# Diagonal blocks of a mixing layer as full squares, stored by channel

**Profile.** How to read it: one execution, slowest core, us unless ns; L and a number is a source line. 1 busy time by engine, 2 the same in 40 slices (tenths; PEclk the granted TensorE clock), 3 DMA queues, 4 the chain that set the end, 5 groups by cost and what they waited for, 6 DMA issues and landing times.

```text
span 3335.6 us, 30618 instructions
## 1 busy us (share of the span) xinstructions
PE 1945.0 (58%) x5594; PEld 709.2 (21%) x5594; DVE 1706.1 (51%) x2150; ACT 1252.4 (38%) x2840; POOL 1436.4 (43%) x2340
## 2 busy tenths in 40 slices
PE   6666666576555656645565656656656564454434
PEld 0000000122222222212222222222222222222222
DVE  7777777565444545544544545545545543223331
ACT  4666566523223333323323323333333333223222
POOL 0000000027656667757675666666766764000011
PEclk7666766777777777778787878887778787677666
DMA  9999999979999999999999999899999999777787
GB/s 405 421 422 421 422 421 422 348 148 232 193 203 240 232 222 238 229 194 234 221 214 234 236 215 237 218 229 232 245 239 224 233 204 220 134 140 128 124 132 100
DMA packets 570167, 817.20 MB, mean 245 GB/s; under 512 B 173582, under 2 KB 476686, under 8 KB 537230
## 3 DMA queue, kind: packets, MB, share of 16 engines
q1 hardware_dynamic: 195856, 409.30, 38.2%
q0 software_dynamic: 183808, 248.99, 32.5%
q10 hardware_dynamic: 190334, 157.36, 25.0%
HBM read 545.59 MB, written 268.44 MB: 244 GB/s over the span
## 4 chain that ended last, share of the span: by engine, by line
DMA 37%; issue 25%; ACT 14%; PE 13%; ACTq 7%; POOL 2%; POOLq 1%; SPq 0%; DVE 0%; DVEq 0%
DMA mixed_in<-in_x 13%; DMA out<-result 13%; DMA turned<-in_x 11%; PE psum L592 10%; ACT result L505 7%; ACTq L286 6%; ACT mixed_in L435 6%; PE psum L598 2%; POOL out L363 2%; ACTq L282 1%; POOLq L363 1%; ACT mixed_in L430 0%; PE psum L575 0%; PE psum L573 0%; ACT result L432 0%
## 5 line engine op out<-in xcount | busy, mean ns | idle before, releaser
L592 PE MATMUL psum<-mixed_in,mix 128*128 128x512 f32 (+3 forms) x2304 | 1267.2, 706 | 1127.5 <-DMA mixed_in<-in_x 603.5
L363 POOL DMA_DIRECT2D out<-result x1792 | 1116.6, 624 | 1218.3 <-ACT result L505 1007.0
L505 ACT ACTIVATE result<-psum,per_row_now 128x256 f32<-128x256 f32 (+3 forms) x2304 | 827.7, 470 | 1690.1 <-issue 1068.9
L787 DVE STREAM_TRANSPOSE turned<-result 64x2048 f32<-64x2048 f32 x224 | 515.9, 2303 | 1035.7 <-ACT result L505 689.2
L592 PEld LDWEIGHTS psum<-mixed_in,mix 128*128 128x128 f32 x2304 | 535.7, 246 | 1752.3 <-issue 1702.1
L688 DVE STREAM_TRANSPOSE mixed_in<-turned 64x2048 f32<-64x2048 f32 (+3 forms) x288 | 613.1, 2129 | 8.9 <-PE psum L598 1.6
L538 PE MATMUL psum<-turned,result 128*32 128x512 f32 x2048 | 425.4, 920 | 216.2 <-DMA turned<-in_x 216.2
L642 DVE BATCH_NORM_STATS2 result<-turned 128x6 f32<-128x512 f32 x640 | 394.7, 679 | 0.0
L367 POOL DMA_DIRECT2D out<-turned x448 | 263.7, 589 | 189.2 <-issue 155.3
L598 PE MATMUL psum<-along_now,spread 96*128 96x512 bf16 (+3 forms) x1152 | 281.6, 368 | 0.0
L430 ACT ACTIVATE mixed_in<-turned 128x2048 bf16<-128x2048 f32 x96 | 183.4, 1910 | 230.1 <-DMA turned<-in_x 230.1
(11 more groups left out here) (96 smaller groups left out, 150.6 us busy)
## 6 DMA issues: line engine op xcount, KB each, us to landing
turned<-in_x SPq DMA_DIRECT2D x256, 1024.0 KB, 14.2
turned<-in_x SPq DMA_DIRECT2D x480, 256.0 KB, 18.0
mixed_in<-in_x ACTq DMA_DIRECT2D x472, 256.0 KB, 12.6
out<-result POOLq DMA_DIRECT2D x1792, 64.0 KB, 10.0
out<-turned POOLq DMA_DIRECT2D x448, 256.0 KB, 11.4
out<-result ACTq DMA_DIRECT2D x32, 256.0 KB, 9.9
turned<-in_x SPq DMA_DIRECT2D x32, 192.0 KB, 14.0
mixed_in<-in_x ACTq DMA_DIRECT2D x32, 192.0 KB, 11.4
```

The source lines that it names most:

```text
L363: pool.dma_start(rows.rearrange("m q s -> q m s"), slot.rearrange("p (m s) -> p m s", s=B)).then_inc(direct_stored[kk % 2], 16)
L505: one = nc.scalar.activation(result[:, lo + c0:lo + B], banks[:, m, c0:], ACT.Identity, bias=per_row_now[:, par, k * M_UNIT + m:k * M_UNIT ...
L592: nc.tensor.matmul(banks[j], mix[:, :], mixed_flat[:, lo:lo + BANK].rearrange("p (m s) -> p m s", s=B)[:, :, c0:], start=True, stop=False, ...
L787: return v.transpose(unit_strips(LOWER, par, k, 0), unit_side(result, LOWER, k, 0).rearrange("p m (b s) -> p m b s", s=32))
```

**Starting point.**

| what | value |
|---|---|
| median of 3 runs | 3331.1 us (3326.3 to 3331.19) |
| profiled execution, its own time | 3337.23 us |
| span of the profile | 3335.6 us |
| busy in the span: PE, DVE, ACT, POOL | 58%, 51%, 38%, 43% |
| DMA share and GB/s, 1660 to 2620 us (pair blocks) | 1.00, 229 |
| DMA share and GB/s, 2860 to 3100 us (diagonal blocks) | 0.74, 130 |
| DMA share and GB/s, 3100 to 3336 us (diagonal blocks) | 0.78, 120 |

**Reference program.**

```python
def reference(x, weights, bias):           # x: (1, 16, 2048, 2048), float32
    g = _gn(x)                             # 8 groups of 2 channels
    y  = einsum('bcij,co->boij', g, W8)    # the pixel itself
    y += einsum('bcij,co->boji', g, W6)    # the mirror pixel
    y += (terms of row, column, diagonal and total means, and on the diagonal)
    return x + y + sum(bias)
```

**Modification.** All 256 x 256 pixels of a diagonal block are computed from full rows and full strips, so nothing is turned back. Strips are loaded one channel per transfer, and the rows are stored by GpSimd in 16 transfers per piece, as for the pair blocks, in place of ScalarE's four. The lines that mask and add the diagonal term stay.

```diff
-        def first_col(diag, kk):
-            return kk * ROWS_PIECE if diag else 0
...
-            def load_strips(at_block, par, diag):
-                if not diag:
-                    for c in range(C):
-                        sp.dma_start(channel_side(UPPER, par, c), channel_dram(x, at_block, c)).then_inc(turned_loaded[par], 16)
-                    return
-                for b in range(SB):
-                    w = strip_width(diag, b, 1)
-                    for h in range(2):
-                        sp.dma_start(strip_side(UPPER, par, b, h, w), turned_dram(x, at_block, b, h, w)).then_inc(turned_loaded[par], 16)
+            def load_strips(at_block, par):
+                for c in range(C):
+                    sp.dma_start(channel_side(UPPER, par, c), channel_dram(x, at_block, c)).then_inc(turned_loaded[par], 16)
...
-            def diagonal_block_stores(p, par):
+            def diagonal_block_stores(p):
                 here = place(pool, p, True)
-                pool.wait_ge(taken, p * UNITS + (UNITS - 2 + FREE))
-                store_strips(here, par, range(SB), True)
+                for kk in range(PIECES):
+                    pool.wait_ge(taken, p * UNITS + (2 * kk + 2 + FREE))
+                    store_piece(here, kk)
...
             def evacuate_block(p, par, diag=False, next_diag=False, last=False):
...
                     for m in range(M_UNIT):
-                        lo, c0 = unit_cols(k) + m * B, first_col(diag, k // 2)
-                        one = nc.scalar.activation(result[:, lo + c0:lo + B], banks[:, m, c0:], ACT.Identity,
+                        lo = unit_cols(k) + m * B
+                        one = nc.scalar.activation(result[:, lo:lo + B], banks[:, m, :], ACT.Identity,
                                                    bias=per_row_now[:, par, k * M_UNIT + m:k * M_UNIT + m + 1])
                     one.then_inc(evacuated, 1)
-                    if diag and k % 2 == 0:
-                        if k > 0:
-                            store_diagonal_piece(p, k // 2 - 1)
-                        elif not first_diag:
-                            store_diagonal_piece(p - 1, PIECES - 1)
...
-            def finish_block(p, par, stored, diag=False, next_diag=False, last=False):
+            def finish_block(p, par, stored):
                 for k in range(UNITS):
-                    if diag:
-                        turn_back_below(p, par, k, stored)
-                        add_diagonal(p, k)
-                    else:
-                        turn_back(p, par, k, stored).then_inc(taken, 1)
-                    ahead(p, par, k, diag, next_diag, last)
+                    turn_back(p, par, k, stored).then_inc(taken, 1)
+                    ahead(p, par, k, False)
+
+            def finish_diagonal(p, par, last=False):
+                for k in range(UNITS):
+                    dve.wait_ge(evacuated, p * UNITS + (k + 1 + FREE))
+                    add_diagonal(p, k)
+                    ahead(p, par, k, last)
```

More of the change, by code:

```diff
@@ L49 @@
 PAIR_BLOCKS = BLOCKS - DIAG_BLOCKS
-ROWS_PIECE = 2 * M_UNIT * Q
 FREE = 2
@@ L54 @@
 PIECE_STORES = C * 16
[L55 to L58, removed]
+ALL_DIRECT = BLOCKS * PIECES // 2 * PIECE_STORES
+STRIP_DMAS = C * 16
 V_DIAG, V_ROW, V_COL, VP = 0, 32, 64, 96
@@ L203, in program @@
         direct_stored = [sem(f"direct_stored{k}") for k in range(2)]
-        diagonal_stored = [sem(f"diagonal_stored{k}") for k in range(2)]
         turned_stored = [sem(f"turned_stored{k}") for k in range(2)]
@@ L222, in place, with direct_dram, piece_side @@
             return r, r if diag else eng.snap(eng.to_reg(s))
-        def first_col(diag, kk):
-            return kk * ROWS_PIECE if diag else 0
-        def direct_dram(t, at_block, kk, rr, diag):
+        def direct_dram(t, at_block, kk, rr):
             r, s = at_block
-            c0 = first_col(diag, kk)
-            return t[:, bass.ds(r * M_BLOCK + kk * 2 * M_UNIT, 2 * M_UNIT), rr, bass.ds(s * B + c0, B - c0)]
-        def piece_side(t, base, kk, rr, diag):
+            return t[:, bass.ds(r * M_BLOCK + kk * 2 * M_UNIT, 2 * M_UNIT), rr, bass.ds(s * B, B)]
+        def piece_side(t, base, kk, rr):
             slot = kk % 2
[L235 to L248, removed]
+            return t[base + rr:base + H:Q, slot * PIECE:(slot + 1) * PIECE].rearrange("p (m s) -> p m s", s=B)
         def channel_dram(t, at_block, c):
@@ L256, in channel_side, with unit_strips, unit_side @@
             return turned[lo:lo + 32, par, :].rearrange("p (b c r) -> p b c r", b=SB, c=C8)[:, :, c % C8, :]
-        def unit_strips(base, par, k, b0):
+        def unit_strips(base, par, k):
             v = turned[base:base + H, par, :].rearrange("p (b c r) -> p b c r", b=SB, c=C8)
-            return v[:, b0:, :, k * M_UNIT * Q:(k + 1) * M_UNIT * Q].rearrange("p b c (m q) -> p m b c q", q=Q)
-        def unit_side(t, base, k, c0):
+            return v[:, :, :, k * M_UNIT * Q:(k + 1) * M_UNIT * Q].rearrange("p b c (m q) -> p m b c q", q=Q)
+        def unit_side(t, base, k):
             lo = unit_cols(k)
-            return t[base:base + H, lo:lo + UNIT].rearrange("p (m s) -> p m s", s=B)[:, :, c0:]
+            return t[base:base + H, lo:lo + UNIT].rearrange("p (m b s) -> p m b s", b=SB, s=32)
         mixed_flat = mixed_in[:, :, :].rearrange("p k n -> p (k n)")
@@ L277, in wait_if, with load_rows @@
                 eng.wait_ge(semaphore, value)
[L279 to L287, removed]
+        def load_rows(eng, at_block, kk, rr):
+            eng.dma_start(piece_side(mixed_flat, LOWER, kk, rr),
+                          direct_dram(x_m, at_block, kk, rr)).then_inc(direct_loaded[kk % 2], 16)
         block = ctx.enter_context(nc.Block())
@@ L320, in _ @@
                     load_tile(c, g)
-            def load_strips(at_block, par, diag):
-                if not diag:
-                    for c in range(C):
-                        sp.dma_start(channel_side(UPPER, par, c), channel_dram(x, at_block, c)).then_inc(turned_loaded[par], 16)
-                    return
-                for b in range(SB):
-                    w = strip_width(diag, b, 1)
-                    for h in range(2):
-                        sp.dma_start(strip_side(UPPER, par, b, h, w), turned_dram(x, at_block, b, h, w)).then_inc(turned_loaded[par], 16)
+            def load_strips(at_block, par):
+                for c in range(C):
+                    sp.dma_start(channel_side(UPPER, par, c), channel_dram(x, at_block, c)).then_inc(turned_loaded[par], 16)
             first = block_of(0, False)
-            load_strips(first, 0, False)
+            load_strips(first, 0)
             sp.wait_ge(sums_kept, ROUNDS)
@@ L336, in _ @@
                 for rr in range(Q):
-                    load_rows(sp, first, kk, rr, False)
+                    load_rows(sp, first, kk, rr)
             sp.wait_ge(tables_summed, 1)
             sp.wait_ge(along_ready, 4)
-            load_strips(block_of(1, False), 1, False)
+            load_strips(block_of(1, False), 1)
             def strips_after(p, par, diag=False):
@@ L345, in strips_after @@
                 sp.wait_ge(turned_ready, p * UNITS + UNITS)
-                load_strips(then, par, diag)
+                load_strips(then, par)
             with sp.Fori(0, PAIR_BLOCKS // 2 - 1) as i:
@@ L357, in _, with store_piece @@
         def _(pool):
-            def store_row_channels(at_block, kk, cs):
+            def store_piece(at_block, kk):
                 r, s = at_block
-                for c in cs:
+                for c in range(C):
                     rows = out_m[c, bass.ds(r * M_BLOCK + kk * 2 * M_UNIT, 2 * M_UNIT), :, bass.ds(s * B, B)]
@@ L391, in block_stores @@
                     pool.wait_ge(evacuated, p * UNITS + (2 * kk + 2 + FREE))
-                    store_row_channels(here, kk, range(C))
+                    store_piece(here, kk)
             block_stores(0, 0, first=True)
@@ L401, in _ @@
             with pool.Fori(PAIR_BLOCKS // 2, BLOCKS // 2) as i:
-                diagonal_block_stores(i * 2, 0)
-                diagonal_block_stores(i * 2 + 1, 1)
+                diagonal_block_stores(i * 2)
+                diagonal_block_stores(i * 2 + 1)
             for slot in range(2):
-                pool.wait_ge(diagonal_stored[slot], ALL_DIAGONAL)
                 pool.wait_ge(direct_stored[slot], ALL_DIRECT)
-                pool.wait_ge(turned_stored[slot], PAIR_BLOCKS // 2 * STRIP_DMAS + DIAG_BLOCKS // 2 * DIAG_STRIP_DMAS)
+                pool.wait_ge(turned_stored[slot], PAIR_BLOCKS // 2 * STRIP_DMAS)
         @block.scalar
@@ L466, in _ @@
             bias_slices(0, 0, False)
[L468 to L472, removed]
             def evacuate_block(p, par, diag=False, next_diag=False, last=False):
-                first_diag = isinstance(p, int) and p == PAIR_BLOCKS
                 here = place(act, p, diag)
@@ L483, in evacuate_block @@
                             if k < 4:
```

(76 more changed lines are left out.)

**Outcome.** The kernel now needs 0.73% more time.

The kernel became slower: the median over ten runs is 3353.3 us after the change (3342.7 to 3359.6) against 3329.6 us before (3318.1 to 3337.7), a ratio of 1.0073 with a 95% interval of 1.0056 to 1.0091. The forecast was 3267 us.

What follows compares the result with a forecast made beforehand. Not one engine bounds the stage before; after, transfers (55.9 us) and the result slot (58.6 us) give 59.3 us a block. Eight blocks save 69 us, less 5 us at the end: 3267 us, range 3230 to 3325 us.

Steps and rivals of the forecast that it cites:

- 59.3 us for a diagonal block: Diagonal stage after the change: block time taken a little over both limits, 55.9 us of transfers and 58.6 us.
- loads come late and leave the DMA engines idle: Diagonal stage before: ScalarE waits for masking between row loads and stores, so DMA engines are busy only three quarters.
- The term for the transfers: Diagonal block after: row loads, strip loads and half the stores need 75.7% of a pair block's 73.8 us, 55.9 us.
- The share of busy time: Pair stage DMA, taken as full: 27.6% row loads, 23.8% strip loads, 24.3% half the stores, applied to diagonal blocks.
- The cycle of a result slot: Diagonal stage after: evictions, masking, 16 issues and landing make 29.3 us for one of two slots, 58.6 us a block.
- The tail: Kernel's end: the last piece ends behind 16 issues in place of four, an estimated 5 us lost.
- The stated way to end slower: Diagonal stage: GpSimd's stores land in 19.6 us, a block takes 78 us, kernel about 3415 us; chance of slower 0.12.

**Why the prediction was wrong.**

**Main cause.** The forecast took 59.3 us for a diagonal block, and after the change a block took 69.9 us; eight times that difference is 85 us, nearly the whole gap to the forecast (3353.3 against 3267 us). Two things make it up; the prediction left out the first and had the second too small. The first is a cycle through ScalarE: TensorE mixes the second unit of a piece (a quarter of a block, mixed in two units; 6.2 us), ScalarE issues the next four row loads ahead of evicting it (6.6 us in the piece shown), then evicts it (3.0 us), and only that frees the banks for the next second unit: 16.3 us in the piece shown. With only the four load issues moved behind the eviction, all else as changed, a block took 66.1 us and the kernel 3322.3 us, a ratio of 0.9990 to the kernel before (0.9967 to 1.0013) in place of 1.0073. So the place of the issues is shown to be worth 28 us, as much as the whole loss against the kernel before. The second is the transfers: with the issues out of the way the DMA engines were busy all the time (share 1.03), and with seven eighths of the strips' bytes cut as well a block took 61.7 us and the kernel 3267.4 us. So with the issues out of the way it was the transfers that left no gain.

**Why the kernel before was no slower.** It has the same order of issues, but three of its four pieces in a block have fewer columns: 14.0 us from second unit to second unit at half and a quarter of the columns. It lost its time at another place, a wait of up to 25.5 us for the next block's rows. In 420 us of the diagonal stage the change cut TensorE's waits for rows from 120.2 to 60.8 us, as the prediction meant it to, and raised TensorE's own work by 68 us. Whether the kernel before would also gain by moving its load issues was not run.

**The claim that loads come late and leave the DMA engines idle was right, and filling them brought nothing.** Their share rose from 0.77 to 0.96 and the rate from 131 to 173 GB/s in the diagonal stage. The bytes of a block rose by the same third, from 9.4 to 12.6 MB.

**The term for the transfers was too small.** The prediction took the row stores as half of all stores of the pair stage, and so 55.9 us of transfers a block. The three queues in the diagonal stage hold 39.9 + 32.5 + 23.5 = 95.9% of 69.9 us: 67 us. Most of the difference is in the row stores: they took 6.5 us of engine time per MB, 27 us for a block's 4.2 MB, where the prediction's half share of the pair stage's stores is 4.3 us per MB, 17.9 us. Whether row stores are dearer than the turned stores in that mean, or dearer in this stage, is not settled: with a quarter of each stored, they took 5.0 us per MB. That this limit is real and near is shown by runs: cutting the strips' bytes to an eighth alone gave 0.6%, moving the loads alone 0.8%, both 2.6%.

**The share of busy time was read as a capacity.** With strips cut to an eighth it was 0.77 at 129 GB/s from 2880 to 3200 us; with the loads moved as well it was 0.98 at 146 GB/s, though a block had the same bytes. Per MB that is 6.0 and 6.7 us of engine time, so a sum of shares, the 67 us above too, is no exact floor. The Trainium skill, "Perfetto Trace Analysis", section "Identifying the Most-Contended Engine", says to judge DMA by HBM utilization (the share of the memory's bandwidth in use) and not by occupancy, which 16 engines make misleading. That the share misleads, these two runs show.

**The cycle of a result slot lacked a term.** The prediction had evictions, masking, 16 issues by GpSimd and the landing: 29.3 us for two pieces. One cycle in the trace is 34.7 us. Its issues are 11.0 us where 10.0 were reckoned, the evictions 6.1 and not 7.5, the masking 1.4 and not 2, the landing 6.7 and not 9.8: these terms came to 4 us too much. What was left out are the 9.5 us between the evictions of a piece's two units: 2.9 us until TensorE has mixed the second, and 6.6 us of ScalarE's load issues. The prediction named these issues as part of the trouble before, but dropped them from the cycle after, and it put TensorE's time at nothing.

**Taking the stores off ScalarE was worth nothing that shows.** With full squares stored by ScalarE in four transfers a piece, a block took 70.2 us (ratio 1.0111, 1.0045 to 1.0176); by GpSimd in 16, 69.9 us. Four transfers from GpSimd were no way out either: the block took 74.0 us, but the transfers then took more engine time per MB, so the cost of the 16 issues by themselves is not shown.

**The tail** behind the last masking was foreseen as 5 us longer and is 2.8 us longer.

**The stated way to end slower** needed stores that land in 19.6 us; they landed in a median of 7.2 us. The slower result came another way.

**What to carry to other kernels.**

When a cycle through several engines is summed up, write down everything that stands in program order on each engine between the wait and the release, transfer issues above all: four issues between a matmul and its eviction took 6.6 us here, the eviction 3.0 us. A rate taken from a stage with another mix of transfers need not carry over: from the pair blocks to the diagonal blocks the time per MB went from 4.3 to 6.5 us for stores, from 4.9 to 5.3 for row loads and from 4.1 to 4.7 for strips. If two limits are nearly level, taking away one shows little, and only a run with both away tells their height.

**What the hardware showed that was not expected.**

Storing a piece from GpSimd in 4 transfers of 256 KB was slower than in 16 of 64 KB: 8.6 against 6.5 us of engine time per MB, 74.0 against 69.9 us a block. The Trainium skill, "DMA: Bandwidth & Descriptors", section "Measured (HBM→SBUF, 128 partitions, SWDGE, issued from GpSimd)", advises larger transfers, from a table of loads; for these stores beside two streams of loads the measurement differs, and it decides. Why is not settled.

The issue of a row load of 256 KB or less on ScalarE took 0.56 to 11.4 us in the diagonal stage before, and 0.56 to 2.7 us for 256 KB after (ns min/median/max, 2880 to 3300 us):

```profile
L286 ACTq DMA_DIRECT2D mixed_in<-in_x x96: 564/648/11443, 2889.7 to 3290.4; - x96
...
L258 ACTq DMA_DIRECT2D mixed_in<-in_x x98: 561/1214/2717, 2879.5 to 3296.9; - x98
```

The medians, 0.65 and 1.21 us, suggest that the issues became dearer; added up over this stretch of the trace they come to some 130 us in both, for before the change the four issues of a block's last piece alone could take 12.8 us. With the strips cut to an eighth the median was 2.00 us, with the loads behind the eviction 0.67 us. So that last run took the issues out of the cycle and made them shorter at once; what sets their length stays open, and no run here separates the two.
